# Moving the upper half of the image in full rows, six PSUM banks for the inverse, and an earlier place for the sums

### Which function is being tuned?

```python
def _gn(v, G=16, eps=1e-5):            # mean and variance over 2 channels x 256 x 256
    ...
def _L0_conv_ref(x, w_real, w_imag):   # spectral mixing of the lowest 16 x 16 modes
    x_ft = jnp.fft.fft2(x, axes=(-2, -1))
    x_sub = x_ft[:, :, :m1, :m2]
    out_sub = jnp.einsum('bimn,iomn->bomn', x_sub, weight[:, :, :m1, :m2])
    out_ft = out_ft.at[:, :, :m1, :m2].add(out_sub)
    return jnp.fft.ifft2(out_ft, axes=(-2, -1)).real
def _L1_conv_ref(x, weight, bias, stride, padding):   # 3x3 convolution by a 512-point FFT
    ...
    sh = (fft_H - out_h) // 2          # = 128: only the corner below 130 gets values
    out = sp[:, :, sh:sh + out_h, sw:sw + out_w]
    return out + bias[None, :, None, None]

x = x + _L0_conv_ref(_gn(x), L0_conv_w_real, L0_conv_w_imag)
x = x + _L1_conv_ref(_gn(x), L1_conv_weight, L1_conv_bias, 1, 1)
```

### Which lines change?

The upper half of a sample is stored and loaded in whole rows behind the last added sum of the convolution. For the last sample the lower half's stores wait for the halo's load. Bursts 3 to 7 take their banks from six, and burst 3 goes between two parts of the convolution; the sums 7 and 8 are added ahead of burst 4's additions, and burst 5 waits for them. The matmul of the group sums stands between the parts of the second convolution slot of ten pieces, and the addition of sum 1 behind the variance. Waits of the corner transposes are loosened, and one setup operation of GpSimd is cut into eight.

```diff
--- before.py
+++ after.py
@@ -177,8 +177,7 @@
         conv_mm = sem("conv_mm")
         conv_added = sem("conv_added")
         low_stored = [sem(f"low_stored{q}") for q in range(4)]
-        right_stored = [sem(f"right_stored{q}") for q in range(4)]
-        left_stored = [sem(f"left_stored{q}") for q in range(4)]
+        high_stored = [sem(f"high_stored{q}") for q in range(4)]
         act_step = sem("act_step")
         dve_step = sem("dve_step")
         dve_setup = sem("dve_setup")
@@ -191,8 +190,8 @@
         assert sum(SLOTS) == len(PIECES) == 41
 
         BURSTS = [(a, t) for t in (1, 0) for a in range(4)]
-        SBANK = [(2, 3, 6, 7) if b < 3 else (0, 1, 2, 3) if b % 2 else (6, 7, 4, 5) for b in range(8)]
-        DRAINED = [None, 0, 1, 2, None, 3, 4, 5]
+        SBANK = [(2, 3, 6, 7)] * 3 + [(0, 1, 2, 3), (6, 7, 0, 1), (4, 5, 2, 3), (6, 7, 0, 1), (4, 5, 2, 3)]
+        DRAINED = [None, 0, 1, 2, 3, None, 4, 5]
         DVE_J = [(0, 1, 2) if b % 2 else (0, 1) for b in range(8)]
         ACT_J = [tuple(j for j in range(4) if j not in on_dve) for on_dve in DVE_J]
         N_DVE, N_ACT = sum(map(len, DVE_J)), sum(map(len, ACT_J))
@@ -217,7 +216,7 @@
         QS = (3, 2, 1, 0)
         xr = x.rearrange("b (q c) (t p) w -> b t q p c w", q=4, t=2)
         outr = out.rearrange("b (q c) (t p) w -> b t q p c w", q=4, t=2)
-        FIRST_LOAD, NEXT_LOAD = 32, 48
+        FIRST_LOAD, NEXT_LOAD = 32, (32, 32, 32, 32)
         LAST = samples - 1
 
         def over_samples(step):
@@ -274,6 +273,8 @@
 
                 sp.wait_ge(x1_dve, N_DVE * (n - 1) + dve_done(4))
                 sp.wait_ge(x1_pool, N_ACT * (n - 1) + act_done(4))
+                if n == samples:
+                    sp.wait_ge(halo_in, 32 * n)
                 for q in QS:
                     sp.dma_start(outr[n - 1, 1, q], img[1 - k][:, 1, 8 * q:8 * q + 8, :]).then_inc(low_stored[q], 16)
                 if n > 1:
@@ -283,13 +284,8 @@
 
                 sp.wait_ge(x1_dve, N_DVE * n)
                 sp.wait_ge(x1_pool, N_ACT * n)
-                for q in QS:
-                    send(q, OUTW, W, right_stored[q])
                 if load:
                     sp.wait_ge(halo_in, 32 * n)
-                    for q in QS:
-                        sp.wait_ge(right_stored[q], 16 * n)
-                        fetch_part(q, OUTW, W)
 
                     sp.wait_ge(packed_first, 2 * n)
                     sp.wait_ge(packed, 7 * n)
@@ -299,13 +295,14 @@
                         fetch(n + 1, 1 - k, 1, q)
 
                 sp.wait_ge(conv_added, 9 * n)
-                send(QS[0], 0, OUTW, left_stored[QS[0]])
+                wide_to = (W, W, W, W)
+                send(QS[0], 0, wide_to[QS[0]], high_stored[QS[0]])
                 for i, q in enumerate(QS):
                     if load:
-                        sp.wait_ge(left_stored[q], 16 * n)
-                        fetch_part(q, 0, OUTW)
+                        sp.wait_ge(high_stored[q], 16 * n)
+                        fetch_part(q, 0, wide_to[q])
                     for to in QS[1:3] if i == 0 else QS[3:4] if i == 1 else ():
-                        send(to, 0, OUTW, left_stored[to])
+                        send(to, 0, wide_to[to], high_stored[to])
 
                 sp.wait_ge(edge_added, n)
                 sp.dma_start(out[n - 1, :, CUT:OUTW, 0:OUTW], erow[:, :, :]).then_inc(edge_stored, 16)
@@ -314,8 +311,7 @@
                 turn_over(n, n % 2, n < LAST)
             for q in range(4):
                 sp.wait_ge(low_stored[q], 16 * samples)
-                sp.wait_ge(right_stored[q], 16 * samples)
-                sp.wait_ge(left_stored[q], 16 * samples)
+                sp.wait_ge(high_stored[q], 16 * samples)
             sp.wait_ge(edge_stored, 16 * samples)
 
         @block.tensor
@@ -365,7 +361,6 @@
 
                 if v < 2:
                     pe.wait_ge(x1_dve, N_DVE * n + dve_done(7))
-                    pe.wait_ge(s_copied, N_ACT * n + act_done(7))
                     pe.wait_ge(packed_first, 2 * n + v + 1)
                 else:
                     pe.wait_ge(z_ready, TURNS * n + v - 1)
@@ -383,11 +378,10 @@
                 has_prev = not isinstance(n, int) or n > 0
                 if has_prev:
                     corner_turn(prev, 0)
-                    pe.wait_ge(x1_dve, N_DVE * n)
-                    pe.wait_ge(s_copied, N_ACT * n)
+                    pe.wait_ge(s_copied, N_ACT * prev + act_done(7))
 
                 for i, q in enumerate(QS):
-                    pe.wait_ge(loaded[k][q], FIRST_LOAD + NEXT_LOAD * use)
+                    pe.wait_ge(loaded[k][q], FIRST_LOAD + NEXT_LOAD[q] * use)
                     if i > 0 or has_prev:
                         pe.wait_ge(cols_sb, 4 * n + i)
                     for t in range(2):
@@ -410,11 +404,15 @@
                     last.then_inc(turn_mm, 1)
                     if has_prev:
                         corner_turn(prev, 2 * i + 2)
-                        if i >= 1:
+                        if i == 3:
+                            conv_slot(prev, 2, 0, 5)
+                        elif i >= 1:
                             conv_slot(prev, i - 1)
 
                 pe.wait_ge(moments_ready, n + 1)
                 nc.tensor.matmul(bank[2][:, 0:P], ones[:, :], moments[:, :, :, :], start=True, stop=True).then_inc(sums_mm, 1)
+                if has_prev:
+                    conv_slot(prev, 2, 5)
 
 
                 pe.wait_ge(turn_sb, 4 * n + 4)
@@ -483,7 +481,7 @@
                         pe.wait_ge(xt_read, n + 1)
                         if has_prev:
                             pe.wait_ge(edge_sb, n)
-                    elif b == 4:
+                    elif b == 5:
                         if has_prev:
                             pe.wait_ge(conv_added, 9 * n)
                     else:
@@ -512,8 +510,10 @@
                 nc.tensor.matmul(bank[0][:, 0:2 * C], ones[0:32, :], prod_sum[:, :, :], start=True, stop=True)
                 nc.tensor.matmul(bank[0][:, 2 * C:3 * C], sel[:, 0:P], ospec[:, 0:C], start=True, stop=True)\
                     .then_inc(s2_mm, 1)
-                conv_run(7, 16)
-                for b in range(3, 8):
+                conv_run(7, 11)
+                over_h(3)
+                conv_run(11, 16)
+                for b in range(4, 8):
                     over_h(b)
 
             setup()
@@ -677,8 +677,9 @@
                 nc.gpsimd.tensor_scalar(wide, wide, col(nu, RNU1), None, ALU.mult).then_inc(mix_up, 1)
                 pool.wait_ge(mix_up, 1)
                 for ri in range(2):
-                    last = nc.gpsimd.tensor_tensor(wmix[:, 1, ri].rearrange("p n o -> p (n o)"), wraw[:, ri],
-                                                   wmix[:, 0, ri].rearrange("p n o -> p (n o)"), ALU.subtract)
+                    for m in range(0, M, 4):
+                        last = nc.gpsimd.tensor_tensor(wmix[:, 1, ri, m:m + 4], wraw[:, ri, P * m:P * m + 4 * P]
+                                                       .rearrange("p (n o) -> p n o", o=P), wmix[:, 0, ri, m:m + 4], ALU.subtract)
                 last.then_inc(weights_done, 1)
                 pool.wait_ge(mix_up, 2)
                 nc.gpsimd.tensor_tensor(wconv[:, 1, :, 0:TAPW * C], wide.rearrange("p (a f) -> p a f", a=K3),
@@ -817,7 +818,7 @@
                     then(nc.vector.tensor_scalar(col(sc, to), col(sc, to), col(sc, ROOT2), None, ALU.mult))
 
                 for i, q in enumerate(QS):
-                    dve.wait_ge(loaded[k][q], FIRST_LOAD + NEXT_LOAD * use)
+                    dve.wait_ge(loaded[k][q], FIRST_LOAD + NEXT_LOAD[q] * use)
                     for c in range(8 * q, 8 * q + 8):
                         if has_prev and i == 2 and c == 8 * q:
                             halo_split(n - 1)
@@ -834,7 +835,6 @@
                 nc.vector.tensor_copy(moments[:, 0], mean)
                 nc.vector.scalar_tensor_tensor(moments[:, 1], var, 1.0 / 256, meansq[:, :, :], ALU.mult, ALU.add)\
                     .then_inc(moments_ready, 1)
-                conv_add_of(1)
                 dve.wait_ge(moments_ready, n + 1)
 
                 dve.wait_ge(sums_mm, n + 1)
@@ -846,6 +846,7 @@
                 then(nc.vector.tensor_scalar(col(sc, MUSQ), col(sc, MU), col(sc, MU), None, ALU.mult))
                 then(nc.vector.tensor_scalar(col(sc, VAR), col(sc, MS), col(sc, MUSQ), None, ALU.subtract))
                 nc.vector.tensor_scalar(col(sc, VE), col(sc, VAR), 0.0, EPS, ALU.max, ALU.add).then_inc(var_ready, 1)
+                conv_add_of(1)
                 rsqrt(RS, VE, var_ready, dev_ready)
 
                 nc.vector.tensor_scalar(col(sc, XS), col(sc, RS), X_UP / N, None, ALU.mult)
@@ -977,9 +978,10 @@
                     elif b == 3:
                         advance(9, "variance")
                         conv_add_of(6)
+                    elif b == 4:
+                        advance(1, "over")
                         conv_add_of(7)
                         conv_add_of(8)
```

(1 more changed line is left out.)

### Where does the old version spend its time?

One profiled execution on the slowest core, in us unless ns is written; L12 is line 12 of the kernel. 1 busy time (PEld: TensorE's weight loads), 2 busy tenths in 40 slices (PEclk: granted clock), 3 DMA queues, 4 the chain that ended last, 5 costly groups with the idle time before them and its releaser, 6 DMA issues. The chain is left out here.

```text
span 1181.6 us, 29582 instructions
## 1 busy us (share of the span) xinstructions
PE 989.4 (84%) x12310; PEld 703.0 (59%) x12310; DVE 840.4 (71%) x1939; ACT 529.4 (45%) x933; POOL 543.5 (46%) x508
## 2 busy tenths in 40 slices
PE   3588979799897979989798998879889797988956
PEld 0236738476574846657384765738567474856746
DVE  5668595776858678696867878586775968778541
ACT  2245363543636354463635446363543726344341
POOL 3555271734627163372716346271642817254271
PEclk9669999999999999999999999999999999999878
DMA  9929299596997969799896979979597996979093
GB/s 326 338 86 272 83 260 286 147 282 189 298 255 207 290 186 273 216 291 264 224 272 186 280 227 295 243 210 286 160 288 212 269 283 179 285 205 286 2 288 75
DMA packets 396580, 274.76 MB, mean 233 GB/s; under 512 B 130912, under 2 KB 396064, under 8 KB 396192
## 3 DMA queue, kind: packets, MB, share of 16 engines
q1 hardware_dynamic: 394432, 271.92, 83.4%
q0 software_dynamic: 1056, 0.54, 0.3%
q10 hardware_dynamic: 960, 0.41, 0.1%
HBM read 137.02 MB, written 134.75 MB: 230 GB/s over the span
## 5 line engine op out<-in xcount | busy, mean ns | idle before, releaser
L358 PE MATMUL bank<-wconv,gn 128*128 128x192 f16 (+2 forms) x5904 | 425.3, 233 | 6.9 <-DVE gn L794 4.9
L358 PEld LDWEIGHTS bank<-wconv,gn 128*128 128x128 f16 x5904 | 402.8, 100 | 36.9 <-issue 28.8
L826 DVE BATCH_NORM_STATS2 stats<-img 128x6 f32<-128x512 f32 x512 | 309.5, 678 | 26.9 <-DMA img<-in_x_dram 26.9
L713 POOL TENSOR_TENSOR img<-img,half 128x512 f32<-128x512 f32 x192 | 238.9, 1272 | 194.6 <-ACT half L640 193.6
L961 DVE TENSOR_TENSOR img<-bank,img 128x512 f32<-128x512 f32 x320 | 201.3, 683 | 91.0 <-PE bank L493 90.7
L640 ACT ACTIVATE half<-bank 128x512 f32<-128x512 f32 x192 | 107.7, 596 | 186.7 <-PE bank L493 184.9
L780 DVE SCALAR_TENSOR_TENSOR img<-bank,nu,img 128x512 f32<-128x512 f32 x144 | 97.4, 694 | 124.6 <-PE bank L358 122.9
L691 POOL TENSOR_TENSOR gn<-half,gn 128x512 f16<-128x512 f32 x144 | 150.2, 1043 | 75.9 <-ACT gn L570 75.6
L493 PE MATMUL bank<-shared,et 32*128 32x512 f32 x1024 | 148.2, 660 | 42.8 <-DVE img L961 40.8
L395 PE MATMUL bank<-img,cf 128*32 128x512 f32 x1024 | 138.0, 661 | 52.1 <-DMA img<-in_x_dram 34.6
L697 POOL TENSOR_TENSOR erow<-erow,ecol 32x260 f32<-32x260 f32 x16 | 10.9, 680 | 303.1 <-ACT ecol L578 303.1
(11 more groups left out here) (114 smaller groups left out, 800.5 us busy)
## 6 DMA issues: line engine op xcount, KB each, us to landing
img<-in_x_dram SPq DMA_DIRECT2D x72, 1024.0 KB, 11.3
out_dram<-img SPq DMA_DIRECT2D x64, 1024.0 KB, 9.4
out_dram<-img SPq DMA_DIRECT2D x64, 520.0 KB, 6.5
out_dram<-img SPq DMA_DIRECT2D x64, 504.0 KB, 9.1
img<-in_x_dram SPq DMA_DIRECT2D x56, 520.0 KB, 4.9
img<-in_x_dram SPq DMA_DIRECT2D x56, 504.0 KB, 7.2
img<-in_mix_dram SPq DMA_DIRECT2D x2, 1024.0 KB, 6.7
halo<-img POOLq DMA_DIRECT2D x32, 16.5 KB, 4.5
```

Source lines behind the costliest of these rows:

```text
L358: last = nc.tensor.matmul(conv_ps(u)[:, at:at + (hi - lo) * C], gn[:, gh, j, 2 - a:2 - a + P], wconv[:, wh, a, lo * C:hi * C], start=(j == ...
L713: nc.gpsimd.tensor_tensor(part, part, half[:, copied % 3, :], ALU.add).then_inc(x1_pool, 1)
L826: last = nc.vector.bn_stats(stats[:, c, :], img[k][:, :, c, :])
```

### How fast was the old version?

| | |
|---|---|
| median of three runs | 1195.79 us (1194.43 to 1208.25) |
| the profiled execution's own time | 1183.38 us |
| its span | 1181.6 us |
| TensorE (PE) busy | 989.4 us, 84% |
| VectorE (DVE) busy | 840.4 us, 71% |
| ScalarE (ACT) busy | 529.4 us, 45% |
| GpSimd (POOL) busy | 543.5 us, 46% |
| queue q1 (SyncE's moves) | 271.92 MB, 83.4% of the 16 DMA engines' span |
| HBM | read 137.02 MB, written 134.75 MB |

### What was expected?

Bound by each sample's cycle of storing the upper half, loading the next sample and starting its transforms and statistics; 2.6 + 1.1 - 0.8 = 2.9 us for each of 14 samples, 41 us, gave 1236 us, range 1170 to 1258.

### What happened to the run time?

Slower: a run takes 8.3% more time than it did.

| | before | changed |
|---|---|---|
| median | 1197.74 us (4 runs) | 1294.21 us (1291.01 to 1298.23, 4 runs) |
| ratio, 95% interval | | 1.0835 (1.0795 to 1.0875) |
| span of the profiled execution | 1181.6 us | 1289.2 us |
| first store behind the last added sum to the second quarter's statistics, mean of 14 samples | 15.6 us | 22.0 us |
| from there to the same store of the next sample | 54.1 us | 55.2 us |

The change made the kernel 96 us slower by the medians. The two profiled executions lie 107.6 us apart, as the one before, at 1183.38 us, was shorter than the four behind the median. I call the time of the first store behind the last added sum T0 (563.69 in the earlier trace rows); the two lower rows of the table are read off the traces at each T0.

The account below looks back on a forecast made before the run.

Parts of the forecast that it names:

- the added bytes lie on the path: All rows become 1024 bytes, but twice the bytes now move behind the convolution, where the next sample waits for its loads.
- 18.0 us, so 2.6 us more: First store to second quarter's arrival: five 1.05 MB moves, 13.7 us at 383 GB/s, plus 2.3 and about 2 us.
- round trip and landing: On the store-and-load path: the first store's round trip adds about 2.3 us, the last load's landing about 2 us.
- my 1236: Forecast time in us, from a net 2.9 us for each of 14 reloading samples, 41 us in all.
- The two small terms: Per sample: convolution's end 1.1 us later behind one inverse burst; sums between convolution parts give back 0.8 us.
- The convolution's end: It goes behind one burst of the inverse transforms and so comes 1.1 us later per sample.
- The sums: Placed between two convolution parts, they shorten VectorE's chain: 0.8 of the mixing's 1.60 us wait is given back.
- the way to a faster kernel: Banks' 2 us and sums' 0.8 us both count, saving 2 to 3 us per sample: 1160 us; over 2% faster 0.25.
- That the loads take this gain over: Six banks shorten TensorE's waits for VectorE in the inverse burst, but what follows then waits for loads instead.
- The other side: Full rows arrive as early as half rows did, saving 2 to 3 us per sample: 1160 us; over 2% faster 0.25.
- short rows are slow: In the image's stores and loads, 520-byte rows fill the DMA engines at 189 GB/s; 1024-byte rows run at 383.

### Why was the prediction right in direction and too small?

**The main cause is the move of the whole upper half behind the last added sum of the convolution.** The next sample's transforms and statistics start with the upper half's loads. From the first store behind the last added sum to the second quarter's statistics 15.6 us passed before and 22.0 us after, 6.5 us more (22.03 less 15.56) for each of 14 samples: 90 of the 107.6 us that lie between the two profiled executions, whose medians are 96 us apart. With these moves alone put into the kernel before, it took 1294.12 us, 1.0718 times the kernel before on the same chip (interval 1.0652 to 1.0784); with the old moves and all the rest of the change 1209.75 us, 1.0015 times (0.9976 to 1.0054). The third quarter came another 0.6 us later behind the second (7.8 us, before 7.2).

**That the added bytes lie on the path: right.** The prediction said that twice the bytes now move where the next sample waits. With half of each quarter's channels left out of these moves, rows still 1024 bytes long, the kernel took 1146.93 us, 0.95 of the kernel before, and the second quarter came 13.1 us behind the first store. The change itself doubled the bytes and left the number of rows as it was.

**The step that failed is "18.0 us, so 2.6 us more" for the second quarter's arrival.** The sum had five moves of 1.05 MB at 383 GB/s, 4.3 us of round trip and landing on top, and so 18.0 us from the first store, against 15.4 before. The changed kernel measured 22.0 us, 6.5 more than before. In the sample shown it was 21.65 us, and these 3.65 us over the sum can be laid out by the rates of its stretches; the parts are estimates:

- *Bytes behind the awaited load, about 2.5 us.* 6.1 MB had passed, not 5.24. The store of the last quarter and the load of the third were issued 0.4 and 2.8 us behind the load of the second, and 0.9 MB of them had started when it landed; at 360 GB/s that is 2.5 us. The sum had put this at nothing.
- *The rate, about 0.9 us.* The full stretches on this path ran at 359 and 361 GB/s. The 383 was read where four stores follow one another.
- *Gaps and landing, about 0.3 us.* The slow start (4 us at 262 GB/s), the gap behind the first store (3 us at 59 GB/s) and a dip behind the second wait (3 us at 235 GB/s) cost 4.6 us against 360 GB/s; the sum had 4.3.

The two runs that changed the order of the moves agree. With the last quarter's store issued one load later, 5.8 MB had passed in a sample with 20.7 us (21.5 in the mean). With the stores issued only one ahead, 4.5 MB had passed and there was a second gap of 3 us at 33 GB/s; the second quarter came at 20.2 us, but the later ones so late that the kernel took 1352.47 us. With 4 us more per sample on 14 samples, 56 us, my 1236 would have been 1292; the kernel took 1294.

**The two small terms were of the forecast size and did not matter.** The convolution's end was to come 1.1 us later: from burst 2 to the first store it went from 7.6 to 8.8 us (556.11 to 563.69, and 600.59 to 609.35). The sums were to give back 0.8 us: the mixing's wait for VectorE fell from 1.60 to 0.77 us in one sample, and from 26.5 to 14.8 us in the whole span. Together with the six banks they made no measurable difference with the old moves in place. TensorE's waits before the inverse's matmuls fell from 42.8 to 34.6 us in the whole span, 0.5 us a sample, where the way to a faster kernel had put the banks at 2 us. That the loads take this gain over was forecast. With the old moves and the rest of the change VectorE began the first quarter's statistics 0.4 us earlier behind the first store and the second quarter's no earlier, which agrees; the size is not shown.

**The other side, that the full rows would arrive as early as the half rows, was wrong for a reason that the traces had.** The 189 GB/s on which I leaned for "short rows are slow" mixed a gap at 73 GB/s with a stretch at 287. With the engines full, rows of 520 bytes ran at 287 to 309 GB/s against 350 to 361 for rows of 1024 (315 and 333 where the stores were issued only one ahead). Both in moves of about half a megabyte, short rows brought the second quarter at 15.6 us (16.3 with the rest of the change beside them) and long ones at 13.1. So long rows save 2.5 to 3.2 us on this path, and doubling the bytes costs 8.9. The Trainium skill, "DMA: Bandwidth & Descriptors", section "Specifications", puts the smallest transfer for line rate at 512 bytes. By that, 520-byte and 1024-byte rows would run alike; here they did not, and the measurement decides.

**The range was too narrow at its upper end** (1258 us): it left 22 us above the forecast, 1.6 us a sample, for a sum worked out from a rate read in another stretch, and with a landing of 2 us that no row showed.

**What stays open.** The moves alone measured 1.0718 times the kernel before (interval 1.0652 to 1.0784). The whole change measured 1.0835 (1.0795 to 1.0875) and, on another chip, 1.0784 (1.0722 to 1.0845). Whether the other parts add up to a per cent to the loss is not shown.

### What carries over to other kernels?

Before merging transfers to make rows longer, ask where the bytes stand: short rows moved under other work cost little here (with these moves left out as well, the part of a sample behind the second quarter took 55.0 us, against 55.8 with them), while long rows behind the last dependency cost 96 us though the queue's share of the span fell from 83.4% to 64.9%. Cost a chain of dependent stores and loads by all the bytes issued ahead of the awaited move and 0.3 to 0.9 MB of what is issued behind it, plus a gap of 2.5 to 3 us for each wait that leaves the queue empty, and keep a second move queued to cover later gaps. Before quoting a rate from a stretch, cut the stretch until its DMA share is even.

### What did the runs show of the hardware?

- A load that waits for a store to complete leaves the engines nearly idle for 2.5 to 3 us (27 to 59 GB/s), whether the store had 0.5 or 1 MB. The Trainium skill, "DMA: Bandwidth & Descriptors", section "Anatomy of one DMA — SWDGE (gpsimd) path", gives a fixed cost of about 2 us for one DMA on GpSimd's path, most of it the receipt of the last write. The gaps here, on SyncE's queue, are of that order and somewhat longer.
- Of moves issued behind a load on the same queue, a part starts before the load has landed. In the changed kernel 2.6 MB had passed by the first quarter, where two moves are 2.1, and 6.1 MB by the second, where five are 5.2. With the stores issued only one ahead it was 4.5 MB by the second, where four are 4.2. A load of 1 MB with two stores behind it was ready 6.6 us after its issue (613.79 to 620.43), and with one store behind it after 6.4 us.
- TensorE was idle for 5.0 us before each of the first two quarters. In these waits its granted clock fell from full speed (2.4 GHz) to half (1.2 GHz), 0.62 and 0.65 of full speed in the mean of the two stretches at 361 and 359 GB/s; the sixteen transforms of a quarter then took 3.64 us and not 1.92. The mean of one rose from 661 to 813 ns. This did not set the end: at the second quarter they were done at 634.66 while VectorE's statistics ran to 635.84. Behind the second quarter a sample took 55.2 us, at a mean clock of 0.89 in the whole execution, and 55.0 us with half the bytes, at 0.955.
- The profiled execution of the kernel before took 1183.38 us, less than the four behind its median (1194.43 to 1208.25 us). The part of a sample behind the second quarter took 54.1 us there and 55.9 us with the new moves alone, though the compute engines have the same work in both; the changed kernel had 55.2 and 55.7 us in two executions. So terms of 1 us can't be read from two traces alone.
